# Scan stages: one weight per tile in the projections' bank, side work moved, rows padded

### What does this kernel compute?

```python
def selective_scan(u, delta, A, Bs, Cs, Dv):
    def step(hc, inp):
        u_t, d_t, B_t, C_t = inp
        hc = hc * jnp.exp(d_t[..., None] * A[None]) + (d_t * u_t)[..., None] * B_t[:, :, None, :]
        return (hc, jnp.einsum('bkdn,bkn->bkd', hc, C_t))
    ...
```

```python
dA = dlt[..., None] * A_log[None, :, :, None, :]
phi = jnp.exp(-jnp.cumsum(dA, axis=3))
dbx = dlt[..., None] * jnp.swapaxes(b, 2, 3)[:, :, None] * xs[..., None]
h = phi * jnp.cumsum(dbx / (phi + 1e-12), axis=3)
y = jnp.einsum('bkdln,bknl->bkdl', h, c) + Ds[None, :, :, None]
```

### What was edited?

- The second layer's weight of step 30 of each tile goes to bank XB instead of the ring of three; the ring is counted without it. At steps 29 and 30 ScalarE makes its weights and decays one step further ahead than elsewhere.
- The three logarithms become one instruction of 3 x 448 in the second layer, at step 29 instead of 25. The other side work of that layer is moved to other steps; the totals move from groups 10, 11, 12 to the late half of groups 10, 11, 12, and the first one waits for the scan that used bank XB.
- In the totals of both layers the order of the four matmuls is dl, du, w1, logarithm instead of du, w1, logarithm, dl.
- In the first layer the copy of the last states out of PSUM (`keep_psum`) comes ahead of merge and side work of its step, and the third delta moves from step 41 to 40.
- The rows of dl, du and Hr are 452 words long and begin 2, 2 and 1 words into them.

```diff
@@ -947,14 +947,16 @@
     NBS = 5 if ratio else 6
     HB, YB, XB = (3, 4, 7) if ratio else (2, 4, 7)
     NA, NW = (6, 3) if ratio else (2, 0)
-    TW = T + 1
+    TW, TP = T + 1, T + 4
+    BURST = 29
+    SPARE = BURST + 1
     NQS = NK * NT
     NG = 16 * NQS
     NU = 3 * NG
     n = H * w
     def X(q, c):
 
-        return PS[:, (XB, HB, 2 if ratio else HB + 1)[c] if q == 0 else XB, 0:T]
+        return PS[:, (XB, HB, 2 if ratio else HB + 1)[c] if q == 0 else XB, 1:1 + T]
 
     def use(q, what, c=0):
 
@@ -973,7 +975,8 @@
         db = sb("db", [128, NK, 3])
         ds = sb("ds", [128, 3, NK])
         dsum = sb("dsum", [128, 3])
-        xs, dl, du = sb("xs", [128, 3, T]), sb("dl", [128, 2, 3, T]), sb("du", [128, 2, 3, T])
+        xs = sb("xs", [128, 3, T])
+        dl, du = (sb(i, [128, 2, 3, TP])[:, :, :, 2:2 + T] for i in ("dl", "du"))
         w1 = sb("w1", [128, 3, T])
         if ratio:
             cs = sb("cs", [128, 2, 3, T])
@@ -985,7 +988,7 @@
         dts, rows = sb("dts", [12, T]), sb("rows", [64, T])
         BC = sb("BC", [128, NBS, 2, T])
         Tr = sb("Tr", [128, NTR, 3, T if ratio else TW])
-        Hr = sb("Hr", [128, NH, 3 - ON_DVE, TW])
+        Hr = sb("Hr", [128, NH, 3 - ON_DVE, TP])[:, :, :, 1:1 + TW]
         Hc = sb("Hc", [128, NHC, 3, T])
         st, still = sb("st", [128, 16, 3]), sb("still", [128, 3])
 
@@ -1003,11 +1006,22 @@
         w_done, t2_done = sems("w_done"), sems("t2_done")
         st_done, y_free, merged = sems("st_done"), sems("y_free"), sems("merged")
 
+        def weight_bank(u):
+            q, r = divmod(u, 48)
+            return XB if r == SPARE else (u - q - (r > SPARE)) % NW
+
+        def weight_before(u):
+            n, back = 0, u
+            while n < NW:
+                back -= 1
+                n += back % 48 != SPARE
+            return back
+
         def decay_at(u, first):
             return Ar[:, u % NA, first:TW] if ratio else PS[:, u % NA, first:TW]
 
         def input_at(g, c):
-            return PS[:, (3 * g + c) % NW, 0:TW] if ratio else Tr[:, g % NTR, c, :]
+            return PS[:, weight_bank(3 * g + c), 0:TW] if ratio else Tr[:, g % NTR, c, :]
 
         def state_at(g, c, first):
             return PS[:, HB + c, first:TW] if c < ON_DVE else Hr[:, g % NH, c - ON_DVE, first:TW]
@@ -1027,7 +1041,7 @@
                     e.wait_ge(x_free, use(q, "proj"))
                     e.wait_ge(total_read, 3 * q)
                 for c in range(3):
-                    a = e.matmul(PS[0:76, XB, 0:T], xp[:, k % 2, c, :], xs[:, c, :], start=(c == 0), stop=(c == 2))
+                    a = e.matmul(PS[0:76, XB, 1:TW], xp[:, k % 2, c, :], xs[:, c, :], start=(c == 0), stop=(c == 2))
                 a.then_inc(x_full, 1)
 
             def pre_delta(q, c):
@@ -1037,34 +1051,36 @@
             def total(q, c):
                 s, X_ = q % 2, X(q, c)
                 e.wait_ge(x_free, use(q, "total", c) if q else use(q, "delta", c) + 1)
-                e.wait_ge(minus, q + 1 if ratio else 3 * q + c + 1)
+                if ratio and q and c == 0:
+                    e.wait_ge(s_done, 48 * (q - 1) + SPARE + 1)
                 if c and q:
                     e.wait_ge(total_read, 3 * q + c)
-                e.matmul(X_, K["ident"][:], du[:, s, c, :], start=True, stop=False)
+                e.wait_ge(expd, 3 * q + c + 1)
+                e.matmul(X_, K["ident"][:], dl[:, s, c, :], start=True, stop=False)
+                e.matmul(X_, K["ident"][:], du[:, s, c, :], start=False, stop=False)
+                e.wait_ge(minus, q + 1 if ratio else 3 * q + c + 1)
                 e.matmul(X_, K["nident" if ratio else "ident"][:], w1[:, c, :], start=False, stop=False)
                 e.wait_ge(logd, 3 * q + c + 1)
-                e.matmul(X_, K["ident"][:], logs(q)[:, c, :], start=False, stop=False)
-                e.matmul(X_, K["ident"][:], dl[:, s, c, :], start=False, stop=True).then_inc(x_full, 1)
+                e.matmul(X_, K["ident"][:], logs(q)[:, c, :], start=False, stop=True).then_inc(x_full, 1)
 
             def prepare(q, r):
-                if r == 3:
+                first = 4 if ratio else 3
+                if r == first:
                     proj(q)
-                elif r in (4, 5):
-                    pre_delta(q, r - 4)
+                elif r in (first + 1, first + 2):
+                    pre_delta(q, r - first - 1)
                 elif r == 6 and not ratio:
                     pre_delta(q, 2)
-                elif r == (10 if ratio else 9):
+                elif r == 9 and not ratio:
                     total(q, 0)
-                elif r == 11 and ratio:
-                    total(q, 1)
 
             def prepare_late(q, r):
-                if r == 6 and ratio:
+                if ratio and r == 7:
                     pre_delta(q, 2)
-                elif r == 10 and not ratio:
-                    total(q, 1)
-                elif r == 12:
-                    total(q, 2)
+                elif ratio and 10 <= r < 13:
+                    total(q, r - 10)
+                elif not ratio and r in (10, 12):
+                    total(q, r // 2 - 4)
 
             def gather_n(g):
 
@@ -1117,13 +1133,13 @@
             def keep_rows(q):
                 if q:
                     e.wait_ge(rows_out, 32 * q)
-                e.activation(rows[:], PS[0:64, XB, 0:T], ACT.Copy).then_inc(x_free, 1)
+                e.activation(rows[:], PS[0:64, XB, 1:TW], ACT.Copy).then_inc(x_free, 1)
 
             def keep_dts(q):
                 if q:
                     e.wait_ge(x_full, use(q - 1, "delta", 2) + 1)
                 e.wait_ge(x_full, use(q, "proj") + 1)
-                e.activation(dts[:], PS[64:76, XB, 0:T], ACT.Copy)
+                e.activation(dts[:], PS[64:76, XB, 1:TW], ACT.Copy)
 
             def absolute(q, c):
                 s, k = q % 2, q // NT
@@ -1153,8 +1169,6 @@
 
             def loga(q, c):
                 e.wait_ge(expd, 3 * q + c + 1)
-                if ratio and q:
-                    e.wait_ge(cs_ready, 3 * q)
                 e.activation(logs(q)[:, c, :], du[:, q % 2, c, :], ACT.Ln, bias=K["one"][:]).then_inc(logd, 1)
 
             def delta(q, c):
@@ -1168,19 +1182,21 @@
                         step(q, at.index(s))
 
             def logs_together(q, i):
-                for c in range(3):
-                    loga(q, c)
+                e.wait_ge(expd, 3 * q + 3)
+                if q:
+                    e.wait_ge(cs_ready, 3 * q)
+                e.activation(logs(q)[:], du[:, q % 2], ACT.Ln, bias=K["one"][:]).then_inc(logd, 3)
 
             def rows_or_dts(q, i):
                 (keep_dts, keep_rows)[i](q)
 
             if ratio:
-                SIDE = {gather: (5, 7, 8), rows_or_dts: (10, 11), absolute: (13, 17, 21), positive: (14, 18, 22),
-                        expo: (16, 20, 23), logs_together: (25,), delta: (32, 36, 41)}
+                SIDE = {gather: (5, 7, 10), rows_or_dts: (13, 14), absolute: (16, 20, 25), positive: (17, 22, 26),
+                        expo: (19, 23, 28), logs_together: (29,), delta: (34, 38, 42)}
             else:
                 SIDE = {gather: (4, 6, 7), rows_or_dts: (10, 11), absolute: (13, 16, 19), positive: (14, 17, 20),
                         expo: (15, 18, 21), one_plus: (22, 23, 25), minus_w: (24, 27, 30), loga: (26, 28, 31),
-                        delta: (29, 35, 41)}
+                        delta: (29, 35, 40)}
             MERGE = (1, 2, 4) if ratio else (0, 1, 3)
 
             def merge(q, c):
@@ -1203,11 +1219,13 @@
                 g, c = divmod(u, 3)
                 q, nn = divmod(g, 16)
                 e.wait_ge(cs_ready, 3 * (q + 1))
-                if u >= NW:
-                    e.wait_ge(s_done, u - NW + 1)
+                if u % 48 == SPARE:
+                    e.wait_ge(x_free, use(q + 1, "delta", 2) + 1 if q + 1 < NQS else use(q, "total", 2) + 1)
+                elif u >= NW:
+                    e.wait_ge(s_done, weight_before(u) + 1)
                 if u == 0:
-                    e.wait_ge(zeroed, 1)
-                e.activation(PS[:, u % NW, 1:TW], cs[:, q % 2, c, :], ACT.Tanh, scale=A2[:, q // NT, c, nn:nn + 1],
+                    e.wait_ge(zeroed, 2)
+                e.activation(PS[:, weight_bank(u), 1:TW], cs[:, q % 2, c, :], ACT.Tanh, scale=A2[:, q // NT, c, nn:nn + 1],
                              bias=K["lneps"][:]).then_inc(w_done, 1)
 
             def keep_psum(g):
@@ -1242,23 +1260,27 @@
             for c in range(3):
                 absolute(0, c)
                 positive(0, c)
-            for step in (expo, loga) if ratio else (expo, one_plus, minus_w, loga):
+            for step in (expo,) if ratio else (expo, one_plus, minus_w, loga):
                 for c in range(3):
                     step(0, c)
+            if ratio:
+                logs_together(0, 0)
             for c in range(3):
                 delta(0, c)
             if not ratio:
```

(23 more changed lines are left out.)

### What does the profiler show before the change?

How to read it: one execution, slowest core, us unless ns; L and a number is a source line. 1 busy time by engine, 2 the same in 40 slices (tenths; PEclk the granted TensorE clock), 3 DMA queues, 4 the chain that set the end, 5 groups by cost and what they waited for, 6 DMA issues and landing times. The chain is left out here.

```text
span 16705.6 us, 189354 instructions
## 1 busy us (share of the span) xinstructions
PE 13571.3 (81%) x38048; PEld 5620.9 (34%) x38048; DVE 14926.7 (89%) x20527; ACT 12298.3 (74%) x27189; POOL 12620.4 (76%) x6313
## 2 busy tenths in 40 slices
PE   7988978888888878888888886877777777777777
PEld 2222223333333333333333333533333333333333
DVE  6666669999999988999999996889999988999998
ACT  3555567777777766777777774588888968888996
POOL 0000059999999978999999994289999968999996
PEclk9999989999999999999999998988888888888988
DMA  1100023333333333333333332122222212222221
GB/s 24 19 14 17 5 74 113 112 113 112 111 111 111 111 96 107 112 113 113 111 111 111 111 111 80 49 78 85 85 84 83 84 48 80 85 85 84 83 84 46
DMA packets 543207, 1404.94 MB, mean 84 GB/s; under 512 B 135566, under 2 KB 191926, under 8 KB 539430
## 3 DMA queue, kind: packets, MB, share of 16 engines
q1 hardware_dynamic: 542034, 1392.84, 29.0%
HBM read 1311.24 MB, written 58.30 MB: 82 GB/s over the span
## 5 line engine op out<-in xcount | busy, mean ns | idle before, releaser
L1415 POOL TENSOR_TENSOR Tr<-du,BC 128x1344 f32<-128x1344 f32 x2688 | 8174.7, 3041 | 138.5 <-DVE du L1283 137.2
L1079 PE MATMUL PS<-Hc,ident 128*128 128x448 f32 x16128 | 7115.6, 578 | 1363.7 <-POOL Hc L1424 1133.9
L1079 PEld LDWEIGHTS PS<-Hc,ident 128*128 128x128 f32 x16128 | 3063.8, 199 | 5308.9 <-issue 2706.6
L1200 ACT ACTIVATE PS<-dl,A 128x448 f32<-128x448 f32 x5376 | 3401.9, 633 | 1599.8 <-DVE Hr L1333 1054.9
L1424 POOL TENSOR_TENSOR Hc<-Hr,BC 128x448 f32<-128x448 f32 (+1 forms) x2688 | 3603.9, 1341 | 602.2 <-DVE Hr L1333 527.1
L1333 DVE TENSOR_TENSOR_SCAN PS<-PS,Tr 128x449 f32<-128x449 f32 x3584 | 3711.0, 1078 | 93.0 <-ACT st L1216 82.4
L1340 DVE TENSOR_TENSOR Hc<-PS,BC 128x448 f32<-128x448 f32 x4480 | 2568.9, 607 | 0.0
L1210 ACT ACTIVATE PS<-cs,lneps,A 128x448 f32<-128x448 f32 x2688 | 1935.1, 720 | 18.8 <-DVE PS L1333 1.0
L1333 DVE TENSOR_TENSOR_SCAN Hr<-PS,Tr 128x449 f32<-128x449 f32 x1792 | 1938.4, 1082 | 0.0
L1333 DVE TENSOR_TENSOR_SCAN Hr<-Ar,PS 128x449 f32<-128x449 f32 x1792 | 1931.7, 1078 | 0.0
L1315 DVE SCALAR_TENSOR_TENSOR PS<-PS,Tr 128x448 f32<-128x448 f32 x2688 | 1651.1, 614 | 223.2 <-ACT PS L1210 203.6
(11 more groups left out here) (271 smaller groups left out, 15394.8 us busy)
## 6 DMA issues: line engine op xcount, KB each, us to landing
BC<-bcscratch SPq DMA_DIRECT2D x5376, 224.0 KB, 3.6
zscratch<-zst SPq DMA_DIRECT2D x84, 224.0 KB, 1.9
bcscratch<-rows SPq DMA_DIRECT2D x336, 56.0 KB, 1.7
z<-zscratch SPq DMA_DIRECT2D x28, 672.0 KB, 4.8
xg<-mid SPq DMA_DIRECT2D x12, 1176.0 KB, 7.9
xr<-mid SPq DMA_DIRECT2D x56, 168.0 KB, 2.7
rl<-rows SPq DMA_DIRECT2D x56, 168.0 KB, 3.3
Q<-part SPq DMA_DIRECT2D x72, 98.0 KB, 4.4
```

The lines of the kernel that those rows point to most:

```text
L1079: e.matmul(PS[:, YB + c, 0:T], K["ident"][:], Hc[:, g % NHC, c, :], start=False, stop=(nn == 15)).then_inc(y_done, 1)
L1200: e.activation(decay_at(u, 1), dl[:, q % 2, c, :], ACT.Exp, scale=A[:, q // NT, c, nn:nn + 1]).then_inc(a_done, 1)
L1415: e.tensor_tensor(Tr[:, g % NTR] if ratio else Tr[:, g % NTR, :, 1:TW], du[:, q % 2], b, ALU.mult).then_inc(t_done, 1)
```

### How fast was the old version?

| what | before |
|---|---|
| median of 3 runs | 16709.1 us |
| the profiled execution, its own time | 16707.54 us |
| its span | 16705.6 us |
| VectorE (DVE) busy | 14926.7 us, 89% |
| TensorE (PE) busy | 13571.3 us, 81% |
| GpSimd (POOL) busy | 12620.4 us, 76% |
| ScalarE (ACT) busy | 12298.3 us, 74% |
| first layer of scans, decays (L1200) | from 2336.5 to 10117.9 us |
| second layer of scans, weights (L1210) | from 10987.4 to 16406.3 us |
| a scan of 449 on VectorE (L1333) | 1078 ns |
| a weighting of 448 on VectorE (L1315) | 614 ns |
| a projection of 448 on VectorE (L1340) | 607 ns |
| a weight (L1210), a decay (L1200, second layer) on ScalarE | 720 ns, 657 ns |
| TensorE's granted clock | 0.933 of full speed |

### What was predicted before the run?

VectorE was taken to bound the two layers of scans, a microsecond counting only where it idles; 16709 - 150 - 60 - 25 = 16474 us, 26 us given back for GpSimd waits make 16500 us, range 16390 to 16650 us.

### Faster or slower?

Run time went down by 1.7%.

The changed kernel takes 16423.35 us (median of 4 runs, 16414.29 to 16425.9), the kernel before 16712.81 us in the runs beside it: a ratio of 0.9826, interval 0.9809 to 0.9843. The forecast was 16500 us, with a range of 16390 to 16650 us.

What follows compares the result with a forecast made beforehand.

Steps and rivals of the forecast that it cites:

- Only VectorE's idle time counts: Both layers of scans: VectorE fills them, so a microsecond counts only where VectorE stands idle.
- GpSimd is nearly full, so 26 us come back as waits for it: Both layers of scans: GpSimd runs nearly as full as VectorE, so 26 us of the gain turn into waits.
- The way to a slower time: GpSimd's 2688 products: 452-word rows add 0.15 us each, costing 400 us, about 16870 us; chance of slower 0.07.
- One microsecond of waiting is left per tile at the logarithms: Second layer: VectorE's wait for ScalarE's weights falls from 3.6 us to 1 us per tile.
- The sum behind it: Second layer, after scan 29: VectorE has some 4.4 us of work, ScalarE needs about 5.1 us.
- All of the 3.6 us of waiting per tile in the second layer come from the table loads and logarithms: Second layer: ScalarE's block of load, logarithms, load causes the 203.6 us wait, 3.6 us in each of 56 tiles.
- The forecast of 150 us for the stretch: Second layer of scans: with 1 us of waiting left per tile, 150 us go.
- The state copy moved ahead gives 60 us in the first layer: First layer: copying the last states ahead of side work, which holds VectorE for 82.4 us, gains 60 us.
- The logarithm as the last matmul frees 25 us of the waits for the deltas: First layer: totals ready about 0.55 us sooner; of 82.1 us, some 38 us are starts, 25 us gained.

Runs made afterwards that it cites:

- the kernels in between: The kernel before with only the padded rows, 16721.48 us; the changed kernel without the bank XB weight and the extra step ahead, 16472.71 us.

### Why was the prediction right in its total and wrong in several of its steps?

The change saved 286 us of the profiled span, 209 us were forecast, and the total came out inside the range, 77 us from the middle, with errors in both directions. The main cause: VectorE, which fills both layers of scans, no longer waits for ScalarE's instructions that stood at the wrong step. In the first layer two edits carry it, each undone alone in the changed kernel: with the copy of the last states put behind the side work the layer took 105 us more (the kernel 111 us), with the third delta one step later 49 us more (the kernel 61 us). They add up to 154 of the layer's 156 us. In the second layer the kernels in between give the parts of its 123 us: the moved side work, the single logarithm and the new totals together 85 us, the extra weight in bank XB 53 us, and the padded rows take 15 us back. How the 85 us divide was not measured; with the side work alone at its old steps the layer took 101 us more, but ScalarE's wait for the projection was then larger (82.7 us) than the kernel before had it (49.4 us).

- **Only VectorE's idle time counts.** Right: the padded rows made GpSimd's 2688 products 16% shorter (3041 to 2565 ns), yet alone in the kernel before they gave a ratio of 1.0008 (0.9998 to 1.0017), and without them the changed kernel took 16429 instead of 16423 us.
- **GpSimd is nearly full, so 26 us come back as waits for it.** Wrong: with the old rows, and so with GpSimd at its old length, the changed kernel was only 6 us slower, and in its layers of scans VectorE waited for those products 4 times, 12 us in all. The way to a slower time, that the padded rows would lengthen GpSimd's products by 0.15 us, had the wrong sign: they shortened by 0.48 us.
- **One microsecond of waiting is left per tile at the logarithms.** The number is right, 2.68 us before and 1.04 us after, but by luck. The sum behind it, 4.4 us of VectorE work against 5.1 us on ScalarE, gives 0.7 us. Counted from the end of the scan of step 29 the trace has 5.0 against 6.0 us. VectorE has more, as the subtraction takes 1.54 us, not 0.83 us. ScalarE's block (table load, logarithm, table load) is itself shorter, as the single logarithm saves 0.37 us, not 0.2 us; but it starts 1.25 us after that scan has ended. The forecast had ScalarE waiting there for the scan, while it was still making the weight and the decay of the extra step.
- **All of the 3.6 us of waiting per tile in the second layer come from the table loads and logarithms.** This step failed. Of 203.6 us, 145 us stood at the table loads (2.68 us, 54 times); the other 59 us stood elsewhere in the tiles, in many of them behind ScalarE's copy of the projection, which waited for TensorE (49.4 us in 28 tiles). The forecast of 150 us for the stretch met 123 us, but the extra weight carried only about 50 us of it; the moved side work, with the single logarithm and the new totals, carried more, and the forecast gave the move itself no price.
- **The state copy moved ahead gives 60 us in the first layer.** The mechanism was right and the term too small: 105 us in the stretch. The forecast took three quarters of the wait's 82.4 us; all of it went, and with it about 25 us of overlap that 229 short stalls had broken.
- **The logarithm as the last matmul frees 25 us of the waits for the deltas.** Wrong in the mechanism. The total had been ready 3.4 us before ScalarE read it; with the new order of matmuls kept and only the third delta moved back from step 40 to 41, those waits returned (59.3 us, 114 times, against 62.1 us, 114 times, in the same stretch of the kernel before), and 49 us of time.

The difference to the forecast adds up: 71 us more in the first layer (156 against 85), 27 us less in the second, 26 us not given back and 7 us outside the scans make 77 us, the gap between 209 and 286 us.

The Trainium skill bears on the table loads and on the subtraction. "ScalarE: Activation LUTs", section "What ACT_TABLE_LOAD costs", has about 1283 ns for a load and about 1380 ns for a drain at each switch. This trace agrees with the load (1.28 us) and shows no such drain: the logarithm starts 1.30 us after the load began, and the next load 1.43 us after the logarithm did. "VectorE: DVE Perf Modes", section "What auto-detection actually checks", says that a one-source operation with both operands in SBUF takes its two-port mode if the outermost dimensions longer than one are both even or are equal. The trace fits: 834 ns for 1344 elements where source and destination are one unbroken row each, 1539 ns where the source is three padded rows.

### What carries over to other kernels?

Where one engine fills a stretch, list every instruction of another engine that it waits for, with the step at which that one was issued and the time at which its own input was ready; moving it by one step may free a wait that faster work on other engines can't. Count a short stall on VectorE as its idle time plus the overlap that it breaks, here about 0.11 us each. Price an instruction that stands just ahead of a stall at nothing as long as a stall is left: the subtraction 0.25 us shorter made the stall behind it 0.24 us longer, and 0.69 us longer made it 0.69 us shorter. And when work is put ahead of a block to cover it, subtract the time by which that work delays the block: one more weight gave VectorE 2.0 us to do and started the block 1.0 us later.

### What did the runs show of the hardware?

- GpSimd's product of two SBUF tensors depends on how the rows lie. With contiguous rows of 448 words 1344 elements took 3041 ns; with rows of 452 words that begin two words in, 2565 ns; 448 elements of dl times xs went from 1136 to 978 ns. Whether the lead or the longer row does it was not tried.
- VectorE's subtraction and GpSimd's products held each other up where the rows are contiguous. In the changed kernel with the old rows the subtraction began while GpSimd still worked on a projection and took 1.29 us instead of 0.83 us, and GpSimd's next product took 3.65 us instead of 3.04 us:

```profile
12026.55 1.29 DVE L1313 TENSOR_SCALAR w<-du 128x1344 f32<-128x1344 f32 x1
```

```profile
12025.21 1.92 POOL L1448 TENSOR_TENSOR Hc<-Hr,BC 128x896 f32<-128x896 f32 x1
12027.09 3.65 POOL L1439 TENSOR_TENSOR Tr<-du,BC 128x1344 f32<-128x1344 f32 x1
```

  In the kernel before it was the other way round: the subtraction began 0.16 us ahead of GpSimd's projection and took 0.83 us, and the projection took 2.45 us instead of 1.93 us. With the padded rows the subtraction takes 1.54 us and a product beside it 2.56 us, its usual length. This is what the Trainium skill states under "SBUF — State Buffer", section "Who interferes with whom": VectorE in a two-port mode and GpSimd share a pair of ports, and whoever comes second waits for the whole instruction.
